# Rebuilding the stretch between an FFT loop and an attention block on eight cores, with diagonal matrices from ScalarE

## What was changed

- The loads of `w_min`, the source and its transpose are issued ahead of the loop; GpSimd folds the norm weights into `w_min` and makes the source's 1/rms ahead of the loop, ScalarE its squares.
- The first batch's source keys and values are projected at the loop's end, the second's in slot 6.
- The dot products of the first batch are made half by TensorE (four kernels, from `oT`) and half by VectorE, those of the second all by TensorE. Only the first batch is turned back at once; the second batch's turning follows between other work, all of it copied out by ScalarE.
- The weighed sum takes kernels 0 to 3 on VectorE, and 4 to 7 on TensorE, as products with diagonal matrices diag(exp(score)), which ScalarE writes from `eye`; for the second batch too, ahead of slot 0.
- The first batch's tokens are transposed and projected without batch norm's gain and offset and without 1/rms: the gain goes into ScalarE's copy of the transposed tokens (`xg`, `xb`), 1/rms and the film shift's rows into the bias addition.
- Queries and keys are projected, rotated and cut by halves of the heads rather than by halves of the rows; the second batch's weighing is done in slot 0, its projections in slot 1, its cutting in slots 2 and 3.

```diff
+        layer_early = [(n_sq[:], d["sq_norm_w"]), (n_s[:], d["s_norm_w"]), (w_min[:], tiles(d["mha_in_wT"]))]
+        layer_src = [(src[b][:], tiles(d["fside"][b])) for b in range(OWN)]
+        layer_bias = [(b_min[:], d["mha_in_b"].partition_broadcast(P)), (w_qkv[:], tiles(d["qkv_wT"]))]
+        layer_srcT = [(srcT[b][:], tiles(d["fsideT"][b])) for b in range(OWN)]
+        layer1 = [(w_out[:], tiles(d["out_wT"])), (w_mout[:], tiles(d["mha_out_wT"])),
                   (w_gate[:], tiles(d["gate_wT"])), (w_gu[:], tiles(d["gu_wT"])),
...
+        def keys_and_values(bank, b, tt):
+            for part in range(2):
+                m = project(bank, part * L, tt, srcT[b], w_min, (1 + part) * L, L)
+            return m
...
+                for loads, done in ((layer_early, early_in), (layer_src, src_in), (layer_bias, bias_in),
+                                    (layer_srcT, srcT_in), (layer1, weights_in)):
+                    for to, from_ in loads:
+                        pool.dma_start(to, from_).then_inc(done, 16)
+                nc.gpsimd.memset(rms_eps[:], RMS_EPS).then_inc(pads_ok, 1)
+                for t in VX:
+                    nc.gpsimd.memset(t[:], 0.0).then_inc(pads_ok, 1)
+                pool.wait_ge(pads_ok, 1 + OWN)
+                for t in VX:
+                    nc.gpsimd.memset(value_heads(t)[:, :, :, ONE_COL:VW], 1.0).then_inc(pads_ok, 1)
+                pool.wait_ge(early_in, 16 * len(layer_early))
+                for kt in range(NT):
+                    for lo, hi, norm in ((0, L, n_sq), (L, 3 * L, n_s)):
+                        f_ = nc.gpsimd.tensor_scalar(w_min[:, kt, lo:hi], w_min[:, kt, lo:hi], norm[:, kt:kt + 1], None,
+                                                     ALU.mult)
+                f_.then_inc(fold_ok, 1)
+                for b in range(OWN):
+                    pool.wait_ge(src_ms_ok, at(b, NT, NT))
+                    nc.gpsimd.tensor_tensor(mse[:, b, 0], ms[:, b, 0], rms_eps[:], ALU.add).then_inc(mse_ok[0], 1)
+                    pool.wait_ge(mse_ok[0], b + 1)
+                    pool.wait_ge(consts, 1)
+                    nc.gpsimd.tensor_tensor(rstd[:, b, 0], mse[:, b, 0], mhalf[:], ALU.pow).then_inc(rs_ok[0], 1)
...
-                pool.wait_ge(weights_in, 16 * len(layer1))
-                for kt in range(NT):
-                    for lo, hi, norm in ((0, L, n_sq), (L, 3 * L, n_s)):
-                        f_ = nc.gpsimd.tensor_scalar(w_min[:, kt, lo:hi], w_min[:, kt, lo:hi], norm[:, kt:kt + 1], None,
-                                                     ALU.mult)
-                f_.then_inc(fold_ok, 1)
...
+                act.wait_ge(src_in, 16 * OWN)
+                act.wait_ge(csum_ok, NT * SUMS_ON_SCALAR)
+                for b in range(OWN):
+                    for tt in range(NT):
+                        use = NT * b + tt
+                        unused = y[:, 2].rearrange("p t c -> p (t c)")[:, use * L:(use + 1) * L]
+                        nc.scalar.activation(unused, src[b][:, tt, :], ACT.Square, scale=L ** -0.5,
+                                             accum_out=ms[:, b, 0, tt:tt + 1]).then_inc(src_ms_ok, 1)
...
+                pe.wait_ge(od_ok, GROUPS)
+                pe.wait_ge(srcT_in, 16 * OWN)
+                pe.wait_ge(fold_ok, 1)
+                for tt in range(NT):
+                    keys_and_values(ps[KV_BANKS[tt]], 0, tt).then_inc(kv_ps, 1)
+                turn_pair(0)
+                pe.wait_ge(bias_in, 16 * len(layer_bias))
+                pe.wait_ge(o_dve_ok, GROUPS - 2)
+                for bank, lo, n in ((ps[4], 0, 2 * L), (ps[5], 2 * L, L)):
+                    for kt in range(NT):
+                        m = nc.tensor.matmul(bank[:, 0:n], filmS[:, kt, 0:1].broadcast_to([P, P]), w_qkv[:, kt, lo:lo + n],
+                                             start=(kt == 0), stop=(kt == 1))
+                for i in range(1, 4):
+                    turn_pair(i)
+                pe.wait_ge(turn_act, 2)
                 pe.wait_ge(bn_ok, 2)
-                for b in range(OWN):
-                    for lt in range(NT):
-                        m = nc.tensor.matmul(ps[7][:, b * L + lt * P:b * L + (lt + 1) * P],
-                                             qg[:, lt, b:b + 1].broadcast_to([P, P]), eye[:], start=True, stop=True)
-                m.then_inc(bn_ps, 1)
-                pe.wait_ge(bn_ok, 3)
-                for n in range(2):
-                    for lt in range(NT):
-                        m = nc.tensor.matmul(ps[6][:, n * L + lt * P:n * L + (lt + 1) * P],
-                                             st[:, 5 + n, lt:lt + 1].broadcast_to([P, P]), eye[:],
-                                             start=True, stop=True)
-                m.then_inc(bn_ps, 1)
-                for j in range(TURNS // 2, TURNS):
-                    turn_pair(j)
+                for lt in range(NT):
+                    m = nc.tensor.matmul(ps[0][:, lt * P:(lt + 1) * P], qg[:, lt, 0:1].broadcast_to([P, P]), eye[:],
+                                         start=True, stop=True)
+                m.then_inc(spread_ps, 1)
+                for k in range(VECTOR_K):
+                    for ct in range(NT):
+                        for lt in range(NT):
+                            m = nc.tensor.matmul(ps[1][:, ct * KN + k:ct * KN + k + 1],
+                                                 oT[0][:, lt, k, ct * P:(ct + 1) * P], qg[:, lt, 0:1],
+                                                 start=(lt == 0), stop=(lt == 1))
+                m.then_inc(dots_ps, 1)
...
+                kv_out(ps[KV_BANKS[0]], 0, 0)
...
-                dve.wait_ge(bn_ps, 1)
-                nc.vector.tensor_copy(QGB[:].rearrange("p b l -> p (b l)"), ps[7]).then_inc(QGB2_ok, OWN)
-                dve.wait_ge(QGB2_ok, OWN)
-                dve.wait_ge(turn_act, turned_on(TURNS // 2 - 1))
-                dve.wait_ge(turn_dve, turned_on(1))
-                dot_products(0, dead_dot)
+                dve.wait_ge(turn_act, 1)
+                dve.wait_ge(turn_dve, 1)
+                dve.wait_ge(spread_ps, 1)
+                for i in range(VECTOR_K, KN):
+                    for ct in range(NT):
+                        n = NT * (i - VECTOR_K) + ct
+                        if n >= 2:
+                            dve.wait_ge(dot_ok, n - 1)
+                        nc.vector.tensor_tensor_reduce(dead_dot[:, ct], o2[:, 0, i, ct, :], ps[0][:, 0:L], 1.0, 0.0,
+                                                       ALU.mult, ALU.add, score[:, 0, ct, i:i + 1]).then_inc(dot_ok, 1)
+                dve.wait_ge(kv_ps, 2)
+                kv_out(ps[KV_BANKS[1]], 0, 1)
...
-                def weigh(b):
-
-                    act.wait_ge(norm_ok, b + 1)
-                    for i in range(KN // 2):
-                        for ct in range(NT):
-                            a_ = nc.scalar.activation(o2[:, b, i, ct, :], o2[:, b, i, ct, :], ACT.Copy,
-                                                      scale=score[:, b, ct, i:i + 1])
-                    a_.then_inc(weighed_ok, 1)
+                def diagonals(b):
+
+                    act.wait_ge(sexp_ok, b + 1)
+                    if b:
+                        act.wait_ge(weigh_ps, NT)
+                    for ct in range(NT):
+                        for k in range(VECTOR_K, KN):
+                            nc.scalar.activation(diagonal(ct, k), eye[:], ACT.Copy,
+                                                 scale=score[:, b, ct, k:k + 1]).then_inc(diag_ok, 1)
+
+                def pair_out(j):
+                    act.wait_ge(pair_ps, j + 1)
+                    lo = PAIR_PLACES[j]
+                    nc.scalar.activation(o2[:, 1, 2 * j:2 * j + 2].rearrange("p k t l -> p (k t l)"),
+                                         psum[:, lo:lo + 1024], ACT.Copy).then_inc(pair_ok, 1)
...
+                diagonals(0)
+                pair_out(0)
+                act.wait_ge(rows_ps, 1)
+                nc.scalar.activation(RG[:], ps[TURN_BANK][:, 0:L], ACT.Copy)
+                nc.scalar.activation(BP[:], ps[TURN_BANK][:, L:2 * L], ACT.Copy).then_inc(rows_ok, 1)
                 first_norm_T(0)
+                pair_out(1)
+                pair_out(2)
+                first_parts("q", 0, 0)
+                first_parts("k", 0, 0)
+                second_parts("q", 0, 0)
+                second_parts("k", 0, 0)
+                pair_out(3)
+                keys_out(0, 0)
+                first_parts("q", 0, 1)
+                first_parts("k", 0, 1)
+                keys_out(0, 1)
+                second_parts("q", 0, 1)
+                second_parts("k", 0, 1)
+                maxima_out(0)
+                keys_out(0, 2)
                 softmax_kernels(1)
-                weigh(1)
-                for kind in "qk":
-                    first_parts(kind, 0, 0)
-                for kind in "qk":
-                    first_parts(kind, 0, 1)
-                for tt in range(NT):
```

(266 more changed lines are left out.)

559 lines of the change are left out of this document (262 added, 297 removed).

## What the kernel has to compute

```python
o = jnp.stack([jnp.abs(ifft(qfft * (1 - w_i) + xfft * w_i)) + x for i in range(8)], axis=2)   # (B, C, 8, L)
o = (o - mean) * jax.lax.rsqrt(var + BN_EPS) * gamma + beta      # mean, var over B, C and the kernels
attn = jax.nn.softmax(jnp.einsum('bl,bckl->bck', q, o), axis=-1)
tokens = jnp.einsum('bck,bckl->bcl', attn, o)

x = rmsnorm(tokens, attn_norm_w) * (1.0 + 0.1 * jnp.tanh(scale))[:, None, :] + shift[:, None, :]
q, k, v = split(x @ qkv_w.T + qkv_b)                             # then rope on q and k
tokens = tokens + masked_attn(q, k, v) @ out_w.T + out_b
src = rmsnorm(seq_tokens, s_norm_w)
ck, cv = src @ wk.T + bk, src @ wv.T + bv                        # cross attention, gate, feed-forward follow
```

## Where the time went without the edit

| | us |
|---|---|
| median, lowest, highest of three | 459.22, 454.14, 460.16 |
| profiled execution, its time | 461.49 |
| profiled execution, span of the slowest core (6) | 459.7 |
| span of the fastest core (2) | 446.3 |
| granted TensorE clock, mean of core 6 and of core 2 | 0.859, 0.943 |
| last group's rows come out of the loop, first transposes behind it (core 6) | 205.9 |
| slot 0's first transposed scores (core 6) | 263.9 |

### One profiled run, no edit

One profiled execution on the slowest core, in us unless ns is written; L12 is line 12 of the kernel. 1 busy time (PEld: TensorE's weight loads), 2 busy tenths in 40 slices (PEclk: granted clock), 3 DMA queues, 4 the chain that ended last, 5 costly groups with the idle time before them and its releaser, 6 DMA issues.

```text
span 459.7 us, 5966 instructions; the slowest of 8 cores (446.3 to 459.7 us)
## 1 busy us (share of the span) xinstructions
PE 375.2 (82%) x2100; PEld 289.7 (63%) x2100; DVE 328.1 (71%) x685; ACT 280.1 (61%) x524; POOL 185.4 (40%) x140
## 2 busy tenths in 40 slices
PE   1598899999999999977490677878888888889997
PEld 0487777777777777767360533556565566668885
DVE  5568199999999999997889975585485575413533
ACT  4724379999999999995227422665555554533332
POOL 0180479889898889866333070001300000100100
PEclk9979888888888888885797757899899999979999
DMA  6899300000000000000600000000000000000000
GB/s 191 283 253 307 79 1 0 1 1 1 1 1 0 0 1 0 1 1 1 170 25 0 1 0 1 0 2 2 0 1 1 0 1 2 1 0 1 1 24 23
DMA packets 7105, 15.89 MB, mean 35 GB/s; under 512 B 1732, under 2 KB 4324, under 8 KB 6436
## 3 DMA queue, kind: packets, MB, share of 16 engines
q0 software_dynamic: 1856, 7.48, 6.1%
q1 hardware_dynamic: 4644, 7.89, 5.6%
q10 hardware_dynamic: 576, 0.14, 0.1%
HBM read 15.12 MB, written 0.52 MB: 34 GB/s over the span
## 4 chain that ended last, share of the span: by engine, by line
PE 26%; DVE 16%; ACT 4%; issue 2%; DMA 2%; POOL 1%; SPq 0%; DVEq 0%; ACTq 0%; POOLq 0%
PE bank L1528 7%; DVE mx L1791 5%; PE bank L1365 3%; PE bank L1406 3%; PE bank L1459 3%; PE bank L1541 3%; PE bank L1420 2%; DVE QT L1780 2%; DMA src<-in_fside 2%; PE bank L1512 2%; PE bank L1359 1%; DVE dead L157 1%; PE bank L1445 1%; PE bank L1447 1%; ACT QB L1194 1%
## 5 line engine op out<-in xcount | busy, mean ns | idle before, releaser
L570 PE MATMUL bank<-D,Fw 128*128 128x256 f32 x256 | 75.1, 445 | 8.9 <-POOL Fw L340 7.7
L576 PE MATMUL bank<-D,Fw 128*128 128x256 f32 x256 | 72.8, 436 | 0.0
L352 POOL TENSOR_TENSOR y<-y,o 128x1024 f32<-128x1024 f32 x28 | 66.4, 2370 | 14.3 <-ACT y L442 14.3
L570 PEld LDWEIGHTS bank<-D,Fw 128*128 128x128 f32 x256 | 53.8, 221 | 28.0 <-POOL Fw L340 18.6
L1061 POOL TENSOR_TENSOR rstd<-mse,mhalf 128x2 f32<-128x2 f32 x8 | 6.1, 771 | 158.5 <-DVE mse L1871 74.4
L340 POOL TENSOR_TENSOR Fw<-Fh,wT 128x1024 f32<-128x1024 f32 x32 | 61.3, 1917 | 19.2 <-DVE wT L749 12.9
L576 PEld LDWEIGHTS bank<-D,Fw 128*128 128x128 f32 x256 | 57.0, 223 | 10.2
L1218 ACT ACTIVATE o<-bank 128x512 f32<-128x512 f32 x64 | 37.6, 595 | 35.2 <-PE bank L1447 33.4
L758 DVE SCALAR_TENSOR_TENSOR y<-bank,q_half,od 128x1024 f32<-128x1024 f32 x32 | 40.9, 1279 | 21.1 <-PE bank L576 10.7
L1791 DVE TENSOR_REDUCE mx<-bank 128x2 f32<-128x512 f32 x64 | 41.2, 686 | 12.9 <-PE bank L1420 12.1
L437 ACT ACTIVATE od<-bank,q_half 128x1024 f32<-128x1024 f32 x32 | 35.4, 1107 | 13.5 <-PE bank L570 13.5
(11 more groups left out here) (294 smaller groups left out, 735.9 us busy)
## 6 DMA issues: line engine op xcount, KB each, us to landing
o<-in_xT SPq DMA_DIRECT2D x3, 1024.0 KB, 12.7
w_gu<-in_gu_wT POOLq DMA_DIRECT2D x1, 2048.0 KB, 16.5
o<-in_xT SPq DMA_DIRECT2D x2, 512.0 KB, 6.3
w_down<-in_down_wT POOLq DMA_DIRECT2D x1, 1024.0 KB, 18.5
w_qkv<-in_qkv_wT POOLq DMA_DIRECT2D x1, 768.0 KB, 6.3
w_min<-in_mha_in_wT POOLq DMA_DIRECT2D x1, 768.0 KB, 8.8
y<-in_film_wT SPq DMA_DIRECT2D x1, 512.0 KB, 13.0
w_gate<-in_gate_wT POOLq DMA_DIRECT2D x1, 512.0 KB, 10.5
```

The lines of the kernel that those rows point to most:

```text
L352: nc.gpsimd.tensor_tensor(o_place(n, 1).rearrange("p (k c) -> p k c", k=GK), y[:, n % 3, 1, :].rearrange("p (k c) -> p k c", k=GK), XT[:, ...
L570: m = nc.tensor.matmul(odd_bank[:, k * C:(k + 1) * C], Fw[:, n % 2, 1, k, :], D[:, b, 1, :], start=True, stop=True)
L576: m = nc.tensor.matmul(even_bank(n)[:, k * C:(k + 1) * C], Fw[:, n % 2, 0, k, :], D[:, b, 0, :], start=True, stop=True)
```

## Measured

The kernel now needs 2.9% less time.

The changed kernel takes 442.71 us (median of four, 442.38 to 443.05), the kernel before on the same chip 457.18 us (four executions, 454.14 to 460.16). The ratio, which leaves the slower execution of 460.16 us out, is 0.9705, with a 95% interval of 0.9633 to 0.9777: faster by 3%. The forecast was 451 us, between 442 and 460.

What follows compares the result with a forecast made beforehand. VectorE was taken to bound the way from loop to slot 0. Slot 0 10 us earlier, less 2 and 3 us in later slots, plus 3 us of clock, gave 8 us: 451 us, between 442 and 460.

Steps and rivals of the forecast that it cites:

- set the pace between loop and slot 0: Between loop and slot 0, VectorE is the pacing engine, busy 14.80 of 15 us from 240 to 255 us.
- Half of the first batch's weighing (2.8 us): Ahead of slot 0, seven of the fourteen additions of 5.61 us leave VectorE's path, 2.8 us.
- The second batch's dot products (5.7 us): Between the first batch's normalization and bias addition, these products leave the path to slot 0, 5.7 us.
- Slot 0 "about 10 us earlier": Slot 0 starts about 10 us earlier, near 254 us: some 15 us gross, less 5 us lasting cost.
- The gross gain: Between loop and slot 0, work leaving the path saves some 15 us before any costs come back.
- the copies of source keys and values: Ahead of slot 0 they leave VectorE's list; with other gain, rms and second-batch work, about 7 us together.
- The price of 5 us on the way to slot 0: Ahead of slot 0, source projection, film rows and TensorE's dot and diagonal products come back, 5 us lasting.
- 5 us given back in slots 0 to 6: Second batch's weighing in slots 0 to 3 costs 2 us, the other source projection in slot 6 costs 3.
- 3 us by a higher clock: A less idle TensorE may hold a higher granted clock, worth about 3 us.
- The other side (470 us, TensorE as the serial path): TensorE's list and ScalarE's work delay slot 0, slots 0 to 6 pay 11 us: about 470; slower over 2%: 0.08.

## Review

### Why the prediction was right, and where it was mis-sized

The direction was right, and so was the engine that bound the stretch. The size was low: 6 to 8 us were forecast against medians of 457 to 459 us, and 14.5 were measured; a change within 2% had been called the likeliest (0.49, against 0.43 for a faster kernel).

- **What bound the stretch.** VectorE was said to set the pace between loop and slot 0. It was busy 51.6 of 57.2 us there. With the first batch's eight dot products and four weighed kernels put back on it, the way from the loop's end to slot 0 took 47.7 us instead of 43.5 (medians of the cores), and the kernel 446.9 and 447.8 us in two executions, 451.8 and 451.9 in the two others, in which a pair of cores had a lower clock in the loop. With the normalization put back ahead of the transposition the way took 48.6 us and the kernel 449.2 us (447.4 where no pair of cores had the lower clock).
- **Half of the first batch's dot products: a term that the sum left out.** From the loop's end to the first batch's largest score it took 14.2 us before and 9.5 after. With the dot products back on VectorE it was 12.3, and TensorE, idle for 7.1 us meanwhile, made the first projection at a granted clock of 0.50 (transposition to bias addition 6.3 us instead of 3.8).
- **Half of the first batch's weighing (2.8 us): a term that gave next to nothing.** From the largest score to the end of the weighed sum VectorE alone needed 7.9 us in that same run, the changed kernel 7.3 to 7.4 on half of its cores and 8.7 to 8.9 on the others, as VectorE waits for TensorE's products with the diagonal matrices there. Why both need less than the 9.9 us of the kernel before was not tried.
- **The second batch's dot products (5.7 us).** They cost, but because of their place. On VectorE in the first batch's chain they made the bias addition 6.0 us later and the way to slot 0 4.0 us longer than the same sixteen instructions on VectorE a little later, where they cost nothing (442.97 us against 442.71 with them on TensorE).
- **Slot 0 "about 10 us earlier": the size that missed most.** It measured 13.9 us (57.4 to 43.5, medians of the cores). The gross gain was taken as 15 us; the four steps up to the first turning of cut queries fell by 19.2 us. Beside the dot products of the first batch, the cutting by halves of the heads was left out: bias addition to first turning went from 13.9 to 6.9 us, as the first half is turned while the second is rotated, and the copies of source keys and values, which the forecast had counted, no longer stand between. How much of these 7 us is which was not tried apart.
- **The price of 5 us on the way to slot 0.** It measured 5.3, from the first turning to slot 0, and that the numbers agree is luck: of what was named for it, the source projection (3.7 us) ran ahead of the last group's sum, and the products of the film rows (2.75 us from 200.71 us on, core 2) around it. What stands there on TensorE now are 7.8 us of the second batch's dot products (core 2). Half of the cores took 13.3 us for this part and half 16.8; on the second kind the granted clock was at 0.50 for most of it.
- **5 us given back in slots 0 to 6.** By the medians 1.3 us were (138.4 to 139.7 us from slot 0 to the first gate/up product). The second batch's weighing and the moved source projection fit into time in which the engines waited. Two of the eight cores took 142.5 us, one of them the slowest, whose span sets the time; before, the slowest took 142.0. From 335 to 350 us the granted clock was 0.77 on that core and 1.00 on a core that took 139.7.
- **3 us by a higher clock.** All cores ran the loop at a granted clock of 1.00 after the change, in 149.0 us; before, six of eight were at 0.81 for all or most of it and took up to 154.5. That is code which the change doesn't touch, and the way in which the 3 us were argued, a less idle TensorE behind the loop, isn't what brought them. It isn't the work ahead of the loop either: with that part alone the kernel took 464.6 us, and in the profiled execution (458.6 us) four cores were at 0.81. In two executions of the kernel before every core had a mean clock above 0.92, and their times were 454.0 and 454.5 us, so that some 11.5 of the 14.5 us are the change's shorter way, and about 3 us the clock. Why the changed kernel had no core at 0.81 in four executions stays open, and chance may have a part in it: of 20 executions of five kernels that differ from it only behind the loop, 12 had at least one pair of cores with a mean clock below 0.9; of 14 of the kernel before, 12.
- **The other side (470 us, TensorE as the serial path).** TensorE did become the engine that is nearly always busy, 42.5 of 44.5 us. But taking 10.6 us of one-column products off it changed nothing, as TensorE then waited for VectorE, 2.45 and 4.02 us in two places.

The main cause: the serial chain of the first batch through VectorE, from the loop's end to slot 0, became shorter, 43.5 us instead of 57.4. Three parts were put back on it one at a time: half of its dot products and weighing, the normalization ahead of the transposition, and the second batch's dot products in its middle. They made that way longer by 4.2, 5.1 and 4.0 us. These sum to 13.3 of the 13.9 us, but they are no division of it: the steps up to the first turning fell by 19.2 us, 7.0 of them by halves and copies that none of the three touches, and 5.3 us came back behind them. The three weren't put back together.

Two things that look like causes in the profile weren't. The source's load filled 7.4 us of the chain of waits before, and loading early gave nothing in the old order of the stretch, as VectorE was weighing in that time; whether the shorter stretch would wait for it was not tried. The second batch's diagonals stand in ScalarE's list with 2.4 us right ahead of slot 0's exponents, and on GpSimd instead no difference could be measured (444.9 us, 440.9 to 449.0): slots 0 and 1 wait 4.4 us for the second batch's tokens through VectorE either way.

### What to carry to other kernels

Where two independent batches share an engine's list, write down what must have been done for the first batch to reach the next stage, and move the second batch's work behind that, before making any of it faster: the same 16 instructions cost 4 us or nothing by their place. A factor that is one number per row (1/rms) can be applied behind a projection, and a factor and an offset per column (the gain) in the copy between transposition and projection. Both leave VectorE's chain, which here was worth 5 us; in the run without it TensorE stood idle, fell to its lower clock, and eight products took 3.76 us instead of 1.89. Splitting a piece between two engines pays only if neither waits: half of the dot products on TensorE did, half of the weighing didn't. A load or a copy in the chain of waits is no proof: look at what the engine behind it was doing meanwhile.

### What was not expected of the hardware

The granted clock of 0.81 in the loop, between the two levels of 1.2 and 2.4 GHz, came and stayed by pairs of cores: in the profile before, cores 4 to 7 had it from the loop's start and cores 0 and 1 from between 80 and 90 us on, while cores 2 and 3 stayed at 1.00. Busy times in the loop of the kernel before, 60 to 190 us, first core 6 and then core 2. The columns are start and end, length, then busy time and number of instructions of TensorE's matmuls, its weight loads, VectorE, ScalarE and GpSimd, then the granted clock, the DMA share and GB/s.

```profile
60.00:190.00 130.00, 122.84 (x448) 96.50 (x447) 120.59 (x131) 122.66 (x201) 117.89 (x56) 0.81 0.00 1
```

```profile
60.00:190.00 130.00, 106.12 (x457) 84.19 (x457) 123.83 (x136) 127.27 (x210) 121.55 (x59) 1.00 0.00 1
```

At 0.81 the same matmuls keep TensorE busy 94% of the time instead of 82, and the loop is 5.5 us longer. The Trainium skill, "TensorE: Matmul & The Clock Gate", Part 1, "Seeing it yourself", describes a peak-current limiter that takes a whole die to 13/16 of the clock, which is 0.8125, once three of its cores run dense matmuls. The level agrees with 0.81; that the whole die has it does not: cores 0 and 1 had it while 2 and 3 of the same die had not.

A product with a single moving column costs about its weight load: in the last of the rows below weight loads fill 3.85 of 4.00 us. 16 records of 128x1 took 1.84 us at the upper level of the clock, 115 ns each. The Trainium skill, "TensorE: Matmul & The Clock Gate", section "LDWEIGHTS (loading the stationary operand)", gives the number of columns over 1.2 as nanoseconds, an estimate of 107 ns for 128 columns, which is near the 115 of this trace. Sixteen dot products for 128 rows each are no cheaper this way than on VectorE: the 64 such records took 10.6 us in this kernel, by an estimate from the 115 ns they would take 7.4 at the upper level throughout, and 16 reductions on VectorE 5.5 us.

Two later groups took 3.41 us for 16, 213 ns each, at the lower level of the clock, and TensorE hadn't been idle ahead of it. The changed kernel, core 2, the same columns:

```profile
226.00:229.00 3.00, 3.00 (x22) 2.79 (x21) 2.97 (x8) 2.35 (x4) 0.00 (x0) 1.00 0.00 0
229.00:232.00 3.00, 2.91 (x35) 2.85 (x35) 1.79 (x4) 2.39 (x4) 0.00 (x0) 0.95 0.00 0
232.00:234.00 2.00, 2.00 (x18) 1.84 (x17) 1.19 (x3) 1.88 (x4) 0.00 (x0) 0.50 0.00 0
234.00:238.00 4.00, 4.00 (x22) 3.85 (x20) 2.12 (x5) 1.69 (x3) 0.00 (x0) 0.50 0.00 0
```

TensorE was busy for 11.9 of 12 us, and yet the granted clock fell from 1.00 to 0.50, from 2.4 to 1.2 GHz. What it had run just before were one-column products and turnings of bf16 queries, most of its time by the records a weight load. Cores on which the clock fell this early took 16.8 us from the first turning to slot 0, the others 13.3. On all eight cores it had fallen once before, 8 to 9 us behind the loop's end, on core 2 at 211.2 us, right behind 32 one-column products of the first batch (3.63 us). Whether it was these products that brought it down stays open. With the second batch's on VectorE the granted clock still fell on that way, but TensorE had waited for VectorE first (2.45 us on core 4), and that way was no shorter.
